# A graph network kernel: leftover edge tiles in batches of two, and semaphores that count on through both layers

## What was changed

The setup rounds each half's number of leftover tiles up to batches of two. `off_i` now counts batches, and a new table `turn_i` holds how many batches halves of the same side and the same parity of node tile had before. `leftover` loops over batches, and its body runs for both places of a batch. The gathers of leftover tiles are counted on eight semaphores per layer (parity of the node tile, half, place) in place of one. Buffers and the `used_x` waits stay as they are. Seven semaphores of the node tiles are made once and counted on through layer 2.

```diff
+BATCH = 2
 # setup, gpsimd
+    pool.iota(apart, [[1, NW]], base=128, channel_multiplier=-1, ...).then_inc(const, 1)
 # setup, vector
     dve.wait_ge(pe_steps, 2)
-    dve.wait_ge(const, 9)
+    dve.wait_ge(const, 10)
+    nc.vector.tensor_copy(apart_i, apart)
+    dve.drain()
+    nc.vector.tensor_scalar(apart_i, apart_i, 2, None, ALU.arith_shift_right)
+    dve.drain()
+    nc.vector.tensor_copy(fours, apart_i)
+    dve.drain()
+    nc.vector.scalar_tensor_tensor(fours, fours, 4.0, apart, ALU.mult, ALU.is_equal)
+    dve.drain()
+    nc.vector.tensor_tensor(fours, fours, upper[0:NW, 0:NW], ALU.mult)
...
-    nc.vector.tensor_scalar(tl[0:NW, 2:3], tl[0:NW, 2:3], float(-SPAN), 0.0, ALU.add, ALU.max).then_inc(dve_steps, 1)
+    nc.vector.tensor_scalar(tl[0:NW, 2:3], tl[0:NW, 2:3], float(-SPAN), 0.0, ALU.add, ALU.max)
+    dve.drain()
+    nc.vector.tensor_scalar(left_i[0:NW, :], tl[0:NW, 2:3], float(BATCH - 1), None, ALU.add)
+    dve.drain()
+    nc.vector.tensor_scalar(left_i[0:NW, :], left_i[0:NW, :], 1, None, ALU.arith_shift_right)
+    dve.drain()
+    nc.vector.tensor_copy(tl[0:NW, 2:3], left_i[0:NW, :]).then_inc(dve_steps, 1)
...
+    for b, table in enumerate((lo_i, more_i, off_i, turn_i)):
 # setup, tensor
+    nc.tensor.matmul(ps[7][0:1, 3 * P:3 * P + NW], tl[0:NW, 2:3], fours, start=True, stop=True).then_inc(pe_steps, 1)
 # aggregate
+per_tile = [sem("ag_" + m) for m in "aux wone agg_done scaled var inv nb".split()]   # once, for both layers
-got_x = sem(f"ag{n}_xgot")
+got_x = [[[sem(f"ag{n}_xgot{par}{g}{m}") for m in range(BATCH)] for g in range(2)] for par in range(2)]
 # leftover
+    turn = eng.value_load(turn_i[0:1, ds(2 * t + g, 1)], min_val=0, max_val=TE * NT)
     with eng.If(more > 0):
         with eng.Fori(0, more) as j:
-            body(start(lo + SPAN + j), off + j, g)
+            for m in range(BATCH):
+                body(start(lo + SPAN + BATCH * j + m), off * BATCH + BATCH * j + m, turn + j, m, g)
 # gpsimd
-gather(gbuf[2 * SLOTS], idx_x).then_inc(got_x, 16)
+gather(gbuf[2 * SLOTS], idx_x).then_inc(got_x[par][g][m], 16)
 # tensor
-pe.wait_ge(got_x, 16 * e + 16)
+pe.wait_ge(got_x[par][g][m], 16 * j + 16)
 # everywhere, for the seven semaphores
-dve.wait_ge(agg_done, t + 1)
+dve.wait_ge(agg_done, tiles0 + t + 1)
```

More of the change, by code:

```diff
@@ L91, in gnn_kernel @@
         off_i = sb("off_i", [1, NW], I32)
+        turn_i = sb("turn_i", [1, NW], I32)
         any_i = sb("any_i", [1, NT], I32)
@@ L215, in setup @@
             itile = arena[:, 4608:4608 + NW]
+            left_i = arena[:, 4484:4485].bitcast(I32)
+            apart_i = arena[0:NW, 4160:4160 + NW].bitcast(I32)
+            apart = arena[0:NW, 11032:11032 + NW]
+            fours = arena[0:NW, 11096:11096 + NW]
             gfwd = arena[:, 4700:4700 + QUAD]
@@ L246, in _ @@
                     pool.iota(node_mid[:, :], [[P, NT]], base=-MID, channel_multiplier=1,
+                              allow_small_or_imprecise_dtypes=True).then_inc(const, 1)
+                    pool.iota(apart, [[1, NW]], base=128, channel_multiplier=-1,
                               allow_small_or_imprecise_dtypes=True).then_inc(const, 1)
@@ L373, in _ @@
                     dve.wait_ge(pe_steps, 5)
-                    nc.vector.tensor_copy(r2.rearrange("p (b n) -> p b n", b=3)[:, :, 0:NW],
-                                          ps[7][0:1, 0:3 * P].rearrange("p (b n) -> p b n", b=3)[:, :, 0:NW])
+                    nc.vector.tensor_copy(r4.rearrange("p (b n) -> p b n", b=4)[:, :, 0:NW],
+                                          ps[7][0:1, 0:4 * P].rearrange("p (b n) -> p b n", b=4)[:, :, 0:NW])
                     dve.drain()
-                    for b, table in enumerate((lo_i, more_i, off_i)):
-                        nc.vector.tensor_copy(table[:, :], r2[:, b * P:b * P + NW])
-                    nc.vector.tensor_reduce(rows[0:1, 400:400 + NT], r2[:, P:P + NW].rearrange("p (t g) -> p t g", g=2), AX.X, ALU.add)
+                    for b, table in enumerate((lo_i, more_i, off_i, turn_i)):
+                        nc.vector.tensor_copy(table[:, :], r4[:, b * P:b * P + NW])
+                    nc.vector.tensor_reduce(rows[0:1, 450:450 + NT], r2[:, P:P + NW].rearrange("p (t g) -> p t g", g=2), AX.X, ALU.add)
                     dve.drain()
-                    nc.vector.tensor_copy(any_i[:, :], rows[0:1, 400:400 + NT])
+                    nc.vector.tensor_copy(any_i[:, :], rows[0:1, 450:450 + NT])
                     dve.wait_ge(q_in, 64)
@@ L433, in _ @@
                 def _(pe):
-                    pe.wait_ge(const, 9)
+                    pe.wait_ge(const, 10)
                     pe.wait_ge(dve_steps, 1)
@@ L461, in _ @@
                     nc.tensor.matmul(ps[7][0:1, P:P + NW], tl[0:NW, 2:3], ident[0:NW, 0:NW], start=True, stop=True)
-                    nc.tensor.matmul(ps[7][0:1, 2 * P:2 * P + NW], tl[0:NW, 2:3], upper[0:NW, 0:NW], start=True, stop=True).then_inc(pe_steps, 1)
+                    nc.tensor.matmul(ps[7][0:1, 2 * P:2 * P + NW], tl[0:NW, 2:3], upper[0:NW, 0:NW], start=True, stop=True)
+                    nc.tensor.matmul(ps[7][0:1, 3 * P:3 * P + NW], tl[0:NW, 2:3], fours, start=True, stop=True).then_inc(pe_steps, 1)
                     pe.wait_ge(dve_steps, 8)
@@ L1014, in _ @@
                     for g in range(2):
-                        lo = nc.s_assert_within(dve.value_load(lo_i[0:1, g:g + 1], min_val=0, max_val=TE), 0, TE + 1,
+                        lo = nc.s_assert_within(dve.value_load(lo_i[0:1, g:g + 1], min_val=0, max_val=TE), 0, TE + BATCH,
                                                 skip_runtime_bounds_check_because="a half starts in front of an edge tile, or behind the last")
@@ L1256, in aggregate @@
             rows_in = [sem(f"ag{n}_rows{s}") for s in range(1 if first else 2)]
-            (aux_staged, wone_ready, used, agg_done, agg_free, epi_done, vec_in, scaled,
-             var_ready, inv_ready, nb_ready) = [
-                sem(f"ag{n}_{m}") for m in "aux wone used agg_done agg_free epi vec scaled var inv nb".split()]
-            got_x = sem(f"ag{n}_xgot")
+            used, agg_free, epi_done, vec_in = [sem(f"ag{n}_{m}") for m in "used agg_free epi vec".split()]
+            aux_staged, wone_ready, agg_done, scaled, var_ready, inv_ready, nb_ready = per_tile
+            pairs0 = n * NT * SPAN
+            got_x = [[[sem(f"ag{n}_xgot{par}{g}{m}") for m in range(BATCH)] for g in range(2)] for par in range(2)]
             idx_x_ready, aux_x_ready, wone_x_ready, used_x, held_x = [
@@ L1272, in start @@
             def start(k):
-                return nc.s_assert_within(k, 0, TE + 1, skip_runtime_bounds_check_because=
+                return nc.s_assert_within(k, 0, TE + BATCH, skip_runtime_bounds_check_because=
                                           "every half starts in front of an edge tile, or behind the last")
@@ L1310, in gather, with half_x @@
                                                        bounds_check=NPAD - 1, oob_is_err=False)
-                    def half_x(k, e, g):
+                    def half_x(k, e, j, m, par, g):
                         pool.wait_ge(idx_x_ready, e + 1)
                         hold(pool, SLOTS).then_inc(held_x, 1)
-                        gather(gbuf[2 * SLOTS], idx_x).then_inc(got_x, 16)
+                        gather(gbuf[2 * SLOTS], idx_x).then_inc(got_x[par][g][m], 16)
                     def node_tile(t, par, begin=0):
@@ L1324, in node_tile @@
                                 gather(gbuf[2 * (i % SLOTS) + g], idx[par][:, g * SPAN + i:g * SPAN + i + 1]).then_inc(got[i % SLOTS], 16)
-                        leftover(pool, some, t, half_x)
+                        leftover(pool, some, t, lambda k, e, j, m, g: half_x(k, e, j, m, par, g))
                     node_tile(0, 0, SLOTS)
@@ L1349, in stage, with half_x @@
                         act.drain().then_inc(aux_staged, 1)
-                    def half_x(k, e, g):
+                    def half_x(k, e, j, m, g):
                         act.wait_ge(used_x, e + 1)
@@ L1381, in invert @@
                     def invert(t):
-                        act.wait_ge(var_ready, t + 1)
+                        act.wait_ge(var_ready, tiles0 + t + 1)
                         inverse_root(act, stat).then_inc(inv_ready, 1)
                     def normalise(t):
-                        act.wait_ge(nb_ready, t + 1)
+                        act.wait_ge(nb_ready, tiles0 + t + 1)
                         nc.scalar.activation(o, o, ACT.Identity, scale=stat[:, 14:15], bias=stat[:, 15:16]).then_inc(scaled, 1)
@@ L1445, in pair @@
                         if i == 0:
-                            dve.wait_ge(aux_staged, t + 1)
+                            dve.wait_ge(aux_staged, tiles0 + t + 1)
                         dve.wait_ge(used, SPAN * t + i + 1)
@@ L1516, in refine @@
                     def refine(t):
-                        dve.wait_ge(inv_ready, t + 1)
+                        dve.wait_ge(inv_ready, tiles0 + t + 1)
```

(12 more changed lines are left out.)

## The program it belongs to

```python
def gat_conv(x, edge_index, W, a_src, a_dst, bias, heads, out_ch, concat):
    src, dst = edge_index
    xl = (x @ W).reshape(n, heads, out_ch)
    e = leaky_relu((xl * a_src).sum(-1)[src] + (xl * a_dst).sum(-1)[dst], 0.2)
    e = exp(e - segment_max(e, dst)[dst])
    alpha = e / (segment_sum(e, dst)[dst] + 1e-16)
    return segment_sum(xl[src] * alpha[:, :, None], dst) + bias   # self loops are among the edges

h0 = relu(layernorm(x))
h1 = relu(layer_norm(gat_conv(h0, ..., 4 heads of 256), g1, be1)) + h0 @ Wr1 + br1
h2 =      layer_norm(gat_conv(h1, ..., 1 head of 768), g2, be2)  + h1 @ Wr2 + br2
return x + h2
```

## Baseline

| | |
|---|---|
| time, median of 3 runs | 2634.54 us (2624.47 to 2637.14) |
| the profiled execution's own time | 2634.25 us |
| its span | 2632.5 us |
| TensorE matmul busy | 2137.0 us (81%) |
| VectorE busy | 1620.0 us (62%) |
| GpSimd busy | 1344.6 us (51%) |
| ScalarE busy | 456.2 us (17%) |
| mean granted TensorE clock | 0.95 of full |
| software-made DMA (the gathers) | 380.95 MB, 42.5% of 16 engines' span |

### Its profile

How to read it: one execution, slowest core, us unless ns; L and a number is a source line. 1 busy time by engine, 2 the same in 40 slices (tenths; PEclk the granted TensorE clock), 3 DMA queues, 4 the chain that set the end, 5 groups by cost and what they waited for, 6 DMA issues and landing times. The chain is left out here.

```text
span 2632.5 us, 56052 instructions
## 1 busy us (share of the span) xinstructions
PE 2137.0 (81%) x16880; PEld 1510.5 (57%) x16881; DVE 1620.0 (62%) x4609; ACT 456.2 (17%) x958; POOL 1344.6 (51%) x1543
## 2 busy tenths in 40 slices
PE   1186989881999999999999298897489888888886
PEld 0186777761666666666666188886245545555454
DVE  6664777776577777776665556666355455554554
ACT  1143111112121112111111211111111111111111
POOL 1620000002788887888776200000488888888885
PEclk9999999995999999999999699998799999999998
DMA  3343445443799999999896445454688888888883
GB/s 111 125 167 129 150 147 149 146 130 105 274 342 333 326 330 340 331 322 325 315 325 215 151 151 156 154 158 128 210 282 274 285 282 283 278 276 284 280 283 117
DMA packets 204596, 603.46 MB, mean 229 GB/s; under 512 B 42715, under 2 KB 50047, under 8 KB 204526
## 3 DMA queue, kind: packets, MB, share of 16 engines
q0 software_dynamic: 112224, 380.95, 42.5%
q1 hardware_dynamic: 92302, 221.68, 25.4%
HBM read 625.17 MB, written 56.14 MB: 259 GB/s over the span
## 5 line engine op out<-in xcount | busy, mean ns | idle before, releaser
L1308 POOL DMA_INDIRECT whi<-xl_d,idx_t x686 | 757.9, 1105 | 162.4 <-issue 158.2
L198 POOL TENSOR_TENSOR spare<-spare 128x1 f32<-128x1 f32 x502 | 138.8, 277 | 841.6 <-DVE idx_t L1019 761.1
L1449 DVE TENSOR_TENSOR arena<-arena 128x256 f32<-128x256 bf16 (+1 forms) x1000 | 274.7, 323 | 374.6 <-PE ps L1659 366.6
L1599 PE MATMUL ps<-whi,arena 128*64 128x384 f32 x1600 | 314.6, 523 | 128.9 <-DMA whi<-xl_d,idx_t 87.0
L1308 POOL DMA_INDIRECT wlo<-xl_d,idx_t x294 | 334.0, 1136 | 79.5 <-issue 78.6
L1594 PE MATMUL ps<-whi,arena 128*64 128x256 f32 x2400 | 286.6, 387 | 38.0 <-DVE arena L1449 35.9
L1621 PE MATMUL ps<-whi,wlo 128*128 128x384 f32 (+1 forms) x1100 | 258.5, 376 | 0.0
L1599 PEld LDWEIGHTS ps<-whi,arena 128*64 128x64 f32 x1600 | 106.8, 141 | 250.0 <-issue 199.5
L1594 PEld LDWEIGHTS ps<-whi,arena 128*64 128x64 f32 x2400 | 161.5, 137 | 135.0 <-issue 66.6
L1621 PEld LDWEIGHTS ps<-whi,wlo 128*128 128x128 f32 x1100 | 195.5, 196 | 55.0 <-issue 46.0
L1594 PE MATMUL ps<-wlo,arena 128*64 128x256 f32 x1608 | 196.7, 385 | 3.5 <-ACT arena L1354 3.5
(11 more groups left out here) (284 smaller groups left out, 3200.1 us busy)
## 6 DMA issues: line engine op xcount, KB each, us to landing
arena<-qrow_d SPq DMA_DIRECT2D x208, 256.0 KB, 3.4
arena<-hT_d SPq DMA_DIRECT2D x50, 384.0 KB, 3.1
arena<-in_x SPq DMA_DIRECT2D x48, 384.0 KB, 5.0
xl_d<-arena SPq DMA_DIRECT2D x50, 256.0 KB, 2.2
arena<-xl_d SPq DMA_DIRECT2D x25, 512.0 KB, 6.7
hT_d<-arena SPq DMA_DIRECT2D x25, 512.0 KB
arena<-hT_d SPq DMA_DIRECT2D x25, 512.0 KB, 3.6
wlo<-hT_d SPq DMA_DIRECT2D x25, 512.0 KB
```

What stands on the lines that cost most here:

```text
L198: return pool.tensor_tensor(spare[:, slot:slot + 1], spare[:, 7:8], spare[:, 7:8], ALU.mult)
L1308: return pool.indirect_dma_start(out=buf, out_offset=None, in_=xl_d[n][:, :], in_offset=bass.IndirectOffsetOnAxis(ap=ap, axis=0), bounds_c ...
L1449: last = nc.vector.tensor_tensor(wone[:, i % SLOTS, g, :, :], onehot[par][:, g, i, :].unsqueeze(1).to_broadcast([P, H, HALF]), w_w[par][:, ...
L1599: nc.tensor.matmul(rows_of(agg[par][b], g)[:, 0:CUT], weights[:, 0, :], rows[:, b * CUT:(b + 1) * CUT], start=begin, stop=False, skip_grou ...
```

## On the chip

Change in run time: +1.5%.

| | before | after |
|---|---|---|
| time, median of 4 runs each | 2631.61 us (2624.47 to 2637.14) | 2671.14 us (2668.28 to 2673.52) |
| ratio after to before, 95% interval | | 1.0148 (1.0123 to 1.0172) |
| span of the profiled execution | 2632.5 us | 2666.6 us |
| mean granted TensorE clock | 0.95 | 0.946 |

A forecast was written before the change was run, and what follows sets the result against it. The prediction took TensorE's node tiles to follow without slack, gathers running ahead. It summed 2634.5 + 9 (layer 1) + 7 (layer 2) + 2.5 (setup) = 2653, less a microsecond or two made up by slots: 2651 us, range 2641 to 2661.

The forecast's parts named there:

- both stalls: At each layer's leftover tile, the empty second tile delays the next node tile: about 9 us in layer 1, 7 in layer 2.
- layer 1's stall: At layer 1's leftover tile, TensorE begins the next node tile near 1299.5, not 1291.8; with empty slots about 9 us lost.
- the 7.6 us forecast for its path: VectorE from 1291.2: second tile's index and weights 1.8 us, postponed finish 5.0, next pair's weights about 0.8.
- TensorE's path through the second place: From 1291.2: index and hold 1.0 us, gather issue 1.05, landing 3 to 5, matmuls 1.9; 7 to 9 in all.
- The empty slots: At the node tile behind a leftover, TensorE's slots are empty after the stall, costing 1 or 2 us more.
- the setup's additions: Eight small dependent VectorE operations on the setup's serial path, about 2.5 us with the wider copies.
- The semaphores that count on through both layers: Node-tile semaphores counted on through layer 2 change no wait; no time was given to them.
- The way to a time that isn't slower: Tiles behind a leftover catch up through gather slack, leaving setup and half a stall: near 2641 us; within 0.5%, chance 0.36.

The follow-up runs named there:

- the second kernel: The changed kernel with zero matmuls on TensorE ahead of its leftover register loads and the second place's waits, none after the node tile: 2690.12 us, 1.0216.

## Afterwards

### Why the prediction missed: right mechanism, both stalls sized too small

The forecast was 2651 us, in a range up to 2661; 2671.1 us was measured, 1.48% over the kernel before (1.23% to 1.72%).

**The main cause, as forecast in kind.** Each layer has one half with one leftover edge tile. Rounded up to a batch of two places, it brings an empty second tile through the same single buffers, and its index may be made only after TensorE has used the first. VectorE and GpSimd stand still meanwhile (15.7 and 15.8 us in layer 1), and the next node tile's gathers with them. With batches of one and all else of the change kept, the kernel took 2637.6 us, 1.0024 of the kernel before: the second place is about 33 of the 39.5 us.

**The size of layer 1's stall, "about 9 us", was the step that failed.** The two node tiles concerned took 19.0 us more, in layer 2 14.4 in place of 7. From the first place's end to the next tile's start about 8 us were forecast, and 1 or 2 more for the next tile's gather buffers, its slots, which the stall leaves empty; 12.2 us passed, where it had been 0.6. The forecast followed VectorE's work and the second place's gather. It did not add up GpSimd's path: the next tile's two gathers stand behind the second place's on GpSimd, where they run beside VectorE's postponed finish. The second place's index, hold and gather issue last until 1299.97; a hold of 1.85 us, a gather issue of 2.00 and another to 1305.28 follow, and 4.4 us later TensorE starts. The long hold and issue stood in the trace before the change as well, at the same place, so this sum could have been made from it. Without the second place's gather, so that GpSimd ran on, that part was 8.3 us, bound by VectorE near the 7.6 us forecast for its path, and the kernel took 2653.2 us, 18 less.

**Luck inside the sum.** TensorE's path through the second place was put at 7 to 9 us and took 7.0, but not as its terms said. The rows landed 1.2 us after their gather was issued, not the estimated 3 to 5, and the matmuls took 3.3 us, not 1.9.

**The empty slots cost more too.** From its start to its closing matmuls the next tile took 34.7 us, where it had taken 30.6. With matmuls of zeros that kept the clock full it still took 34.4, with waits for gathered rows, so these 4 us are the slots' and not the 1 or 2 forecast. The 19.0 us of layer 1 are 1.6 for register loads, 1.7 for the first place's half clock, 11.6 up to the next tile's start and 4.1 behind it.

**A term that was missing: the register loads.** The batch loop reads one more value from memory into a register on every engine, for each half of the node tile. The forecast listed the setup's additions and overlooked it. The leftover tile lies in the second half, so eight loads stand ahead of its matmuls in place of six. TensorE's wait there went from 3.5 to 5.1 us in layer 1. With the extra loads taken out and one count for the gathers it was 3.65 us again, and the kernel took 2660.7 us. With them left on TensorE alone it stayed 5.16 us, 2.2 us behind ScalarE: there TensorE's own loads set it. The profile names ScalarE's copy as what ended that wait, which in the changed kernel was true in layer 2 only.

**A second one: TensorE's clock.** Behind these waits its matmuls ran at half the granted clock, 1.2 GHz in place of 2.4: 3.67 us for eight that took 1.94 before. The Trainium skill (TensorE: Matmul & The Clock Gate, Part 1) says the same in general, that the idle state is the half clock and activity releases it; the two levels agree with this trace. It isn't decided by the wait ahead alone: 3.50 us in the kernel before left the clock full, 3.65 us in a kernel with batches of two and no extra load did not, and 3.98 us in layer 2 of the kernel with the load on TensorE alone left it mostly full (1.73 us for four matmuls that take 1.5). Its share is small where gathers bind anyway. When matmuls of zeros had kept the clock full (and cost more than they gave), the stretch from the first place to the next tile took 14.0 us against 15.9.

**Right.** The setup was put at 2.5 us. VectorE's last operation ahead of the weights came 1.5 us later, the first behind a weight load 2.7, and 1.2 us were left at layer 1's first closing matmuls (692.0 and 693.2 us). In the whole time so small a term isn't resolved. The semaphores that count on through both layers were given nothing, and nothing speaks against it: the node tiles away from the leftovers take 31.3 us in layer 1 in both kernels. The way to a time that isn't slower, tiles that catch up afterwards, is refuted for layer 1: the two tiles lost 19.0 us, and the third took the usual 31.3 us and made up nothing.

**Open.** The two layers' tiles and the setup's 2.7 sum to 36 us, the profiled spans differ by 34.1, the medians by 39.5. Without the second gather and without the extra loads, 5 to 6 us of the gain lie outside the tiles with leftovers, which is within what the intervals of about 0.2% allow. The aim of the two places, halves with two and more leftover tiles, doesn't occur in these edges, and buffers of their own for the second place weren't tried.

### What to carry to other kernels

Before you round a rare loop up to whole batches, count how often it runs and with what length: at length one the padding is pure cost. When padding passes through a single buffer, each engine that must wait for its turn also holds back all that stands behind it in its own order; add up the whole chain to the next item's data, gather issues and landings too, and not only the path to the padded item. Look inside a rarely taken branch for register loads and count how many stand ahead of the work: eight of them in TensorE's order, four for each half, left it idle for 5.1 us here.

### What the runs showed of the hardware

- TensorE's loads of values into registers overlap little with the matmuls ahead of them. The first began 1.7 us ahead of the last matmul's end, and when 4.1 us of extra matmuls stood there it began later by nearly as much, 2.0 us ahead of their end. A load took 0.30 us and the next one of the same half came 0.7 to 0.8 us after it. With six loads TensorE idled 3.5 us in layer 1, with eight 4.8 to 5.2.
- The granted clock fell by the stretch: 0.90 and 0.91 in layer 1's two tiles with the second place, 0.94 and 0.97 without it, 1.00 in the kernel before.
- A simple GpSimd operation of 0.2 us lasted 1.85 and a gather issue of 1.03 lasted 2.00 while VectorE ran its 1.22 us operations on two SBUF inputs, before the change and after it. The Trainium skill (GPSIMD Engine Reference, 1. Specifications) says that the two engines share their SBUF interfaces and contend when a VectorE instruction has two SBUF inputs; the trace agrees.
- Code that is jumped over isn't free in the first passes of a loop. With 36 or more matmuls put into a branch that wasn't taken, TensorE idled for 2.9 to 3.6 us at a time in layer 1's first tiles, four times in one kernel and three times in the other. Tile 2 lasted 36.8 and 39.9 us in place of 31.3; a few tiles later it was 31.3 again. The Trainium skill (Runtime: NRT & Kernel Launch, Instruction fetch mechanics) holds that a taken branch to code outside the prefetched window must fetch it first. The trace agrees: in each of the seven idle stretches a transfer of 16 KB began on the DMA queue for instructions (at 692.6, 726.3 and 762.6 us in the second kernel), and between 840 and 1260 us, where the tiles took 31 to 32 us again, that queue moved nothing in either. No run removed these transfers.
